# Linear attention and a routed expert layer in one kernel: the order of PE's and DVE's work around the last batch's ranks

**Trace summary.** The page is one execution under the profiler, slowest core; times in us unless marked ns, Lnnn a source line. Parts: engine busy times, 40 slices in busy tenths (PEclk is TensorE's granted clock), DMA queues, the critical chain, the costliest instruction groups (busy, mean ns, idle before and its releaser), DMA issues.

```text
span 108.1 us, 2599 instructions
## 1 busy us (share of the span) xinstructions
PE 91.4 (85%) x700; PEld 78.6 (73%) x700; DVE 70.9 (66%) x322; ACT 57.7 (53%) x179; POOL 56.4 (52%) x100
## 2 busy tenths in 40 slices
PE   4979999999899796989986985399999999999700
PEld 1438988888768682637976874399999999999600
DVE  5889767498798949597973935407777657754400
ACT  3155876758134415373843970545786757667400
POOL 6537758530775786733373177233553635455450
PEclk9999999999999999999999999759999999999997
DMA  1999999950001011152022155234101000010000
GB/s 64 344 286 371 363 290 291 343 126 0 25 25 50 25 34 50 50 128 46 5 73 83 26 135 136 74 97 103 32 30 49 24 24 7 15 43 21 0 0 0
DMA packets 12125, 10.52 MB, mean 97 GB/s; under 512 B 1472, under 2 KB 9920, under 8 KB 12112
## 3 DMA queue, kind: packets, MB, share of 16 engines
q1 hardware_dynamic: 10576, 7.82, 26.6%
q0 software_dynamic: 1248, 2.14, 6.0%
q10 hardware_dynamic: 288, 0.40, 1.1%
HBM read 7.68 MB, written 3.13 MB: 100 GB/s over the span
## 4 chain that ended last, share of the span: by engine, by line
PE 59%; DVE 10%; ACT 6%; another core or an unknown queue 5%; issue 5%; DMA 4%; POOLq 2%; POOL 1%; SPq 1%; ACTq 1%
PE psum L1315 19%; PE psum L1331 15%; PE psum L1117 4%; PE psum L1159 4%; DVE sc L727 3%; PE psum L1194 3%; DMA x_sb<-in_x_dram 2%; ACT hid L612 2%; PE psum L1300 2%; DVE zed L723 2%; PE psum L1176 2%; PE psum L1185 2%; DMA slot<-routed_rows 2%; PE psum L1137 2%
## 5 line engine op out<-in xcount | busy, mean ns | idle before, releaser
L422 POOL DMA_INDIRECT out_dram<-slot x23 | 22.6, 980 | 24.5 <-issue 10.7
L612 ACT ACTIVATE hid<-psum,b_sb 128x128 f32<-128x128 f32 x92 | 26.4, 370 | 11.5 <-PE psum L1315 10.2
L1315 PE MATMUL psum<-tT,w_st 128*128 128x128 f32 x184 | 25.3, 283 | 2.8 <-ACT tT L603 2.8
L1331 PE MATMUL psum<-w_sb,hid 128*128 x184 | 25.2, 282 | 1.2 <-issue 1.2
L1315 PEld LDWEIGHTS psum<-tT,w_st 128*128 128x128 f32 x184 | 23.1, 198 | 3.2 <-ACT tT L603 3.2
L1331 PEld LDWEIGHTS psum<-w_sb,hid 128*128 128x128 f32 x184 | 23.1, 198 | 1.7 <-issue 1.6
L414 POOL DMA_INDIRECT routed_rows<-rows,slot_at x16 | 16.1, 1008 | 12.1 <-issue 5.5
L990 DVE SCALAR_TENSOR_TENSOR slot<-psum,slot 128x128 f32<-128x128 f32 x23 | 8.1, 350 | 16.3 <-PE psum L1331 12.9
L1244 PE MATMUL psum<-ones_bf 128*128 128x512 bf16 x39 | 10.9, 421 | 1.5 <-DVE ones_bf L645 1.5
L603 ACT COPY tT<-psum 128x128 f32<-128x128 f32 x23 | 6.3, 274 | 7.7 <-remote 6.0
L954 DVE COPY w_st<-w_sb 128x512 f32 x17 | 7.2, 431 | 3.2 <-PE psum L1315 1.9
(11 more groups left out here) (203 smaller groups left out, 152.3 us busy)
## 6 DMA issues: line engine op xcount, KB each, us to landing
w_sb<-in_W_dram SPq DMA_DIRECT2D x2, 1024.0 KB, 8.1
w_sb<-in_W_dram SPq DMA_DIRECT2D x4, 512.0 KB, 9.9
slot<-routed_rows SPq DMA_DIRECT2D x23, 66.0 KB, 1.8
x_sb<-in_x_dram SPq DMA_DIRECT2D x3, 256.0 KB, 4.0
routed_rows<-pad_rows SPq DMA_DIRECT2D x1, 528.0 KB, 6.8
b_sb<-in_b_dram SPq DMA_DIRECT2D x1, 512.0 KB, 7.3
out_dram<-slot POOLq DMA_INDIRECT x23
w_sb<-in_wcat_dram ACTq DMA_DIRECT2D x1, 264.5 KB, 3.5
```

What stands on the lines that cost most here:

```text
L422: pool.indirect_dma_start(out=out_flat, out_offset=bass.IndirectOffsetOnAxis(ap=slot[:, i, NUMBER:NUMBER + 1].bitcast(U32), axis=0), in_=s ...
L612: act.activation(hid[:, i % 2, c, :], src[:, c * P:(c + 1) * P], ACT.Gelu, bias=b1_sb[:, bass.ds(expert[i] * FC + c, 1)]).then_inc(hid_s, 1)
L1315: last = pe.matmul(dst[:, c * P:(c + 1) * P], w1_st[:, i % W1_RING, c * P:(c + 1) * P], tT[:, i % RING, :], start=True, stop=True)
L1331: last = pe.matmul(y_ps[i % 2][:, 0:D], hid[:, i % 2, c, :], w2_sb[c][:].rearrange("p e d -> p (e d)")[:, bass.ds(expert[i] * D, D)], star ...
```

**Old kernel.**

| what | value |
|---|---|
| median of 3 runs | 110.36 us (109.86 to 112.68) |
| the profiled execution | 109.88 us, span 108.1 us |
| PE busy | 91.4 us (85%) |
| DVE, ACT, POOL busy | 70.9, 57.7, 56.4 us |
| mean granted TensorE clock | 0.978 |

**Reference program.**

```python
x = x + _L0_attn_ref(_layernorm(x), wq, bq, wk, bk, wv, bv, wo, bo)     # linear attention, 16 heads, elu(t) + 1
x = x + _L0_ffn_ref(_layernorm(x), Wr, W1, b1, W2, b2)
# _L0_ffn_ref:
router_probs = softmax(x @ Wr)
expert_idx = argmax(router_probs)
h = gelu(x @ w1 + bb1)          # per expert, 128 -> 512
out = p_max * (h @ w2 + bb2)    # of the chosen expert, 512 -> 128
```

**Modification.** On PE the first tile's `hidden(0)` goes ahead of the last `rank_sums`, and the last group of warming products goes between the first two transposes; most warming products are half as wide and the counts of three groups are doubled. PE reads the late tiles' experts ahead of the transpose that waits for late rows instead of behind it. On DVE the last batch's probability is worked out partly ahead of its rank, the reads of the late experts stand ahead of `normal_rows(6)` and the bias of tile 4 is added behind `normal_rows(7)`. On POOL the bound of each indirect DMA is a register that is set once, and the wait for the probability comes first.

```diff
-WARM_LAST = (2, 9, 2, 11, 4)
+WARM_LAST = (2, 18, 4, 22, 4)
...
+            last_row = pool.to_reg((E + 1) * REGION - 1)
+            last_token = pool.to_reg(TOK - 1)
+
             def scatter_rows(b, js):
+                pool.wait_ge(prob_s, b + 1)
                 pool.wait_ge(slot_at_s, b + 1)
-                pool.wait_ge(prob_s, b + 1)
...
-                        in_=rows[:, t, :], in_offset=None, bounds_check=(E + 1) * REGION - 1, oob_is_err=False)\
+                        in_=rows[:, t, :], in_offset=None, bounds_check=last_row, oob_is_err=False)\
...
-                    in_=slot[:, i, xs], in_offset=None, bounds_check=TOK - 1, oob_is_err=False)\
+                    in_=slot[:, i, xs], in_offset=None, bounds_check=last_token, oob_is_err=False)\
...
             def last_slots_and_probability():
                 b = B - 1
                 ts = tiles(b)
+                shifts(b)
+                dve.wait_ge(ex_s, b)
+                dve.tensor_scalar(ex[:, ts, :], ex[:, ts, :], -1.0, 1.0, ALU.mult, ALU.add).then_inc(exp_ch, 1)
+                dve.wait_ge(exp_ch, 1)
+                dve.reciprocal(ex[:, ts, :], ex[:, ts, :]).then_inc(exp_ch, 1)
                 dve.wait_ge(rk_mm, B)
                 dve.tensor_tensor(rk_m[:, ts, :], rk_ps[b].rearrange("p (j e) -> p j e", j=J),
                                   onehot[:, ts, :], ALU.mult).then_inc(rkm_s, 1)
-                dve.wait_ge(ex_s, b)
-                dve.tensor_scalar(ex[:, ts, :], ex[:, ts, :], -1.0, 1.0, ALU.mult, ALU.add).then_inc(exp_ch, 1)
+                dve.wait_ge(exp_ch, 2)
+                dve.tensor_scalar(ex[:, ts, :], ex[:, ts, :], 2.0, -1.0, ALU.mult, ALU.add).then_inc(exp_ch, 1)
                 dve.wait_ge(rkm_s, B)
                 dve.tensor_reduce(rank[:, ts], rk_m[:, ts, :], AX_X, ALU.add).then_inc(rank_s, 1)
-                dve.wait_ge(exp_ch, 1)
-                dve.reciprocal(ex[:, ts, :], ex[:, ts, :]).then_inc(exp_ch, 1)
+                dve.wait_ge(exp_ch, 3)
+                dve.tensor_reduce(exsum[:, ts], ex[:, ts, :], AX_X, ALU.add).then_inc(exsum_s, 1)
                 dve.wait_ge(rank_s, B)
                 dve.scalar_tensor_tensor(out=slot_at[:, ts], in0=first[:, ts], scalar=float(REGION), in1=rank[:, ts],
                                          op0=ALU.mult, op1=ALU.add).then_inc(slot_at_s, 1)
-                dve.wait_ge(exp_ch, 2)
-                dve.tensor_scalar(ex[:, ts, :], ex[:, ts, :], 2.0, -1.0, ALU.mult, ALU.add).then_inc(exp_ch, 1)
-                shifts(b)
-                dve.wait_ge(exp_ch, 3)
-                dve.tensor_reduce(exsum[:, ts], ex[:, ts, :], AX_X, ALU.add).then_inc(exsum_s, 1)
                 dve.wait_ge(exsum_s, J + b)
                 dve.reciprocal(rows[:, ts, PROB], exsum[:, ts]).then_inc(prob_s, 1)
...
-            normal_rows(EARLY + 1)
-            late(21)
-            dve.wait_ge(b2_in, 16)
-            add_bias(0, biased=False)
-            add_bias(1, biased=False)
-            add_bias(2, biased=False)
-            output_rows(3, biased=False)
-            add_bias(3, biased=False)
-            add_bias(4)
             dve.wait_ge(middle_expert, 1)
             expert += late_values(mybir.EngineType.DVE, EARLY)
             dve.wait_ge(late_expert, 1)
             expert += late_values(mybir.EngineType.DVE, EARLY + MIDDLE)
+            normal_rows(EARLY + 1)
+            late(21)
+            dve.wait_ge(b2_in, 16)
+            for i in range(3):
+                add_bias(i, biased=False)
+            output_rows(3, biased=False)
+            add_bias(3, biased=False)
             normal_rows(EARLY + MIDDLE)
+            add_bias(4)
...
-            def keep_warm(n, dst):
+            def keep_warm(n, dst, cols=BANK):
                 for _ in range(n):
-                    pe.matmul(dst, ones_bf[:, 0:P], ones_bf[:], start=True, stop=True)
+                    pe.matmul(dst[:, 0:cols], ones_bf[:, 0:P], ones_bf[:, 0:cols], start=True, stop=True)
...
-            keep_warm(WARM_LAST[1], warm2_ps)
+            keep_warm(WARM_LAST[1], warm2_ps, BANK // 2)
             scores_T(B - 1)
-            keep_warm(WARM_LAST[2], warm2_ps)
+            keep_warm(WARM_LAST[2], warm2_ps, BANK // 2)
...
-            keep_warm(WARM_LAST[3], warm2_ps)
+            keep_warm(WARM_LAST[3], warm2_ps, BANK // 2)
...
             slots_T(0)
+            keep_warm(WARM_LAST[4], warm2_ps, BANK // 2)
             slots_T(1)
-            keep_warm(WARM_LAST[4], warm2_ps)
+            hidden(0)
             rank_sums(B - 1)
-            hidden(0)
             for i in range(SLOT_TILES):
                 rows_late = i + 2 in (2, EARLY, EARLY + 1, EARLY + MIDDLE)
                 if i + 2 < SLOT_TILES and not rows_late:
                     slots_T(i + 2)
                 if i + 1 < SLOT_TILES:
                     hidden(i + 1)
+                if i + 2 == EARLY:
+                    pe.wait_ge(middle_expert, 1)
+                if i + 2 == EARLY + MIDDLE:
+                    pe.wait_ge(late_expert, 1)
+                if late_group(i + 2):
+                    expert += late_values(mybir.EngineType.PE, i + 2)
                 if rows_late:
                     slots_T(i + 2)
-                if i == EARLY:
-                    pe.wait_ge(middle_expert, 1)
-                if i == EARLY + MIDDLE:
-                    pe.wait_ge(late_expert, 1)
-                if late_group(i):
-                    expert += late_values(mybir.EngineType.PE, i)
                 down(i)
```

**Estimate beforehand.** From about 73 us on TensorE was taken as the bound, its end set by the start of tile 7's first product. The sum was 110.36 - 1.0, about 109.4 us, between 107.4 and 110.9.

**Effect.** Slower: a run takes 2.4% more time than it did.

| | kernel before | kernel after |
|---|---|---|
| median of 10 runs | 111.59 us (109.86 to 115.71) | 113.17 us (112.43 to 114.48) |
| ratio | | 1.0243, 95% interval 1.0195 to 1.0292 |
| the profiled execution | 109.88 us, span 108.1 | 113.58 us, span 111.8 |
| mean granted TensorE clock in it | 0.978 | 0.939 |

Some launches of a kernel come out over 1.5% above its quickest; the ratio leaves them out, so it is larger than that of the two medians, which is 1.014. By the ratio the change makes the kernel slower by 2.4%; the interval, 2.0 to 2.9%, lies wholly on the slower side.

What follows compares the result with a forecast made beforehand.

Steps and rivals of the forecast that it cites:

- The sum: Whole kernel: the 110.36 us of the kernel before less 1.0 us of gains, about 109.4 us.
- half-width warming: Warming products on TensorE: the same columns but for the last group, worth nothing.
- the start of tile 7's first product: On TensorE at 69.20 us, released by ScalarE's copy of the transpose: only moving this start moves the end.
- way to slower: ScalarE's stop at tile 7 lengthens by 1.5 us, TensorE's clock stays low longer: 112.8 us; slower by over 2%: 0.07.
- The gains that were counted: Savings on VectorE, GpSimd and the reads: tile 7's rows ready about 1.3 us sooner, about 1 us let through.
- the last batch's one-hot choice to its probability: On VectorE, work put ahead of the rank: probability some 0.3 us sooner, though `hidden(0)` puts the ranks 0.3 us later.
- GpSimd starts 0.64 us behind the probability: GpSimd's first scatter, 0.87 us behind the probability, moves along; one register less may give 0.05 to 0.1 us per scatter.
- The reads of experts: They cost VectorE 1.28 us before tile 7's rows, TensorE 0.60 us before tile 5's second product; both fall into waits.
- 1.0 us of the gains: Share reaching the end, as tile 7's transpose was done long before ScalarE copied it and ScalarE's program is unchanged.
- a pause of ScalarE with a cause of its own: ScalarE's 4.26 us stop before copying tile 7's transpose, no instruction named; if it shrinks and clock holds, 1.7 us more off.

**Why the prediction was wrong.**

The prediction was 109.4 us, from 107.4 to 110.9, most likely within 2% of the kernel before. The kernel measured 113.17 us against 111.59 before, and is slower by 2.4% by the ratio (interval 2.0 to 2.9%). The sum had started from 110.36, the median of three launches; that the kernel before came out at 111.59 over ten explains none of the miss.

**The main cause.** `scores_T(3)` is the four transposes of the last batch in the attention, which ScalarE copies for the next product. Doubling the number of warming products just ahead of it, from 9 to 18, while GpSimd runs the previous batch's train of four row scatters, makes its completion reach ScalarE about 3.5 us late. TensorE then stands idle from 44.5 to 48.2 us, its granted clock falls from 1.00 to 0.50, and the next products, `product_o(3)` and 22 warming products, run at that level. That is shown by edits of one part at a time. The kernel before with nothing but the narrow, doubled products measured 114.87 us against 110.66 (three launches from 114.5 up, one of 110.6); the kernel after with full-width products in half the numbers measured 110.22 against 110.66, and with the one group of 18 put back to 9 wide ones 110.48 against 111.14. With the scatters held until `scores_T(3)` was counted, and all 18 products left in, the copy started 0.04 us behind the transposes and the kernel measured 109.56 us against 111.1. GpSimd's own part of the change is not the cause: alone it measured 111.17 us against 110.66, with the copy 0.98 us late, and the kernel after without it measured 114.76, with the copy 3.53 us late.

**The step that failed.** The prediction priced the warming products in one sentence: half-width warming keeps the same columns and is worth nothing. The columns are the same, and on TensorE's own timeline the 18 products take the 2.1 us that the 9 took (2.13 and 2.11). Counting only busy time hid that they are twice as many instructions. That number is what matters beside early scatters: of products of 512 columns, 18 delayed the copy by 3.11 us and 9 by 0.31 to 0.98, and 18 of 256 columns by 3.53 to 3.54. Nine of 256 columns delayed it by 0.03, but with scatters that started as late as before, so that run does not separate width from number.

**Where the loss was sought.** It was right that the end is set by the start of tile 7's first product: that went from 69.20 to 73.29, and the span grew by 3.7 us. It was wrong to look only at the 20 us ahead of it. It took the attention's last products, from 40 to 48 us, as they were, since no row there showed a wait that the change would touch. Its way to slower had the right kind of event, a pause on ScalarE that no instruction accounts for, with 112.8 us, but at tile 7 and with 7 in 100; it came at `scores_T(3)`, 20 us earlier. That 112.8 lies near the 113.17 measured is luck: 1.5 us of pause on 110.36 make 111.9, and the other 0.9 had no working.

**The gains that were counted.** They are there, and small. With the rest of the change in place and the warming products at full width in half the numbers, the last batch's one-hot choice to its probability takes 1.88 us (50.61 to 52.49) where it took 2.35 (49.47 to 51.82), and GpSimd starts 0.64 us behind the probability instead of 0.87. The reads of experts no longer hold up tile 7's rows or tile 5's second product: neither row has idle time before it in the kernel after, where it was 1.28 and 0.60 us. The kernel with full-width products measured 110.22 us against 110.66, a difference within the scatter of the launches (109.67 to 111.09, and 108.36 to 115.21). The prediction let 1.0 us of the gains through.

**How to read such a gap.** A product's recorded end does not say when another engine hears of it. The Trainium skill states this in Perfetto Trace Analysis, "Summary: the profiler window per engine type": for TensorE the reported end is an estimate, and the propagation of the semaphore is hidden. The trace agrees: the transposes end at 44.04 and the engine that waits for them alone starts at 47.58. The kernel before has the same kind of gap twice, later on: the transpose of tile 4 ends at 55.35 and is copied at 58.43, that of tile 7 ends at 64.61 and is copied at 68.89.

```profile
55.08 0.27 PE L1300 MATMUL psum<-ident,hb 128*128 128x128 f32 x1
...
58.43 0.27 ACT L603 COPY tT<-psum 128x128 f32<-128x128 f32 x1 [1.70 <-remote]
...
64.31 0.30 PE L1300 MATMUL psum<-ident,hb 128*128 128x128 f32 x1
...
67.05 0.99 POOL L422 DMA_INDIRECT out_dram<-slot  x1 [0.43 <-issue]
```

GpSimd scatters through both, and the copies start 0.81 and 0.85 us after the last scatter of the train ends (57.62 and 68.04). At `scores_T(3)` it is alike: in the four kernels with a gap of over 3 us the copy starts 1.0 to 1.4 us after the last of the four scatters ends. That the late completion waits for the train's end is suggested by this and not shown. The prediction met tile 7's row and took it for a pause of ScalarE with a cause of its own. It was a sign that TensorE's completions can arrive late while GpSimd scatters.

**A rival that the trace rules out.** TensorE fetches its instructions during the run, and the change adds some, so a block of instructions that came late could have held it up. The Trainium skill describes this in Runtime: NRT & Kernel Launch, "Instruction fetch mechanics": blocks of 16 KiB, at a cost that is mostly hidden. The trace shows instruction blocks on queues q8 (six in the whole run, 0.10 MB, as before) and q14, but none between 44.1 and 47.5 us; the next comes at 47.68, when ScalarE's copy has already started. The only queues that moved data in that stretch of the kernel after:

```profile
q1 hardware_dynamic: 249, 0.12, 20.8%
q0 software_dynamic: 69, 0.16, 13.6%
```

**What stays open.** Shown are the two ingredients, the number of products ahead and the scatters. By what path they meet no run shows, nor whether the transposes themselves end late or only word of them does, as their recorded ends are estimates. When the scatters fall seems to matter too: with 9 full-width products and the scatters from 41.6 to 41.9 us on, the copy was 0.31, 0.68 and 0.98 us late in three kernels; with 9 products and scatters from 42.2 us on, 0.03 in two. Why the scatters start at 41.6 with 18 products and GpSimd's program as before, where it was 42.2, is open. The effect is also not certain in each launch: with the doubled products alone, one launch of four took 110.6 us, and with 18 wide ones one of four took 111.2. Each gap is read from one launch; the kernel before had launches of 114.38, 115.21 and 115.71 us without a trace, and whether those had the late completion is not known. Both kernels have two more late completions, at 58 and 69 us before and at 64 and 73 us after; whether holding scatters would remove them was not tried.

**What to carry to other kernels.**

Warming products are not free just because they end before the next real product. Where GpSimd scatters at the same time, keep their number small ahead of a product that another engine waits for: for the same columns, take few wide ones and not many narrow ones. When an engine starts microseconds after the recorded end of the only product it waits for, look for what GpSimd is scattering at that time, and try to let the critical completion go first: here one wait, which held four scatters back, turned a loss of 2.4% against the kernel before into a gain of 1.8% (interval 0.8 to 2.8%). Check a change of "fillers" by that gap in the trace, and not by busy time.

**What the runs showed of the hardware.**

- A TensorE completion reached ScalarE 3.11 to 3.54 us after the product's recorded end in four kernels (18 products ahead, scatters from 41.6 to 41.7 us on), 0.31 to 0.98 us in three (9 products, scatters from 41.6 to 41.9 on), and 0.03 to 0.04 us in three (9 products with scatters from 42.2 or 42.4 on, or 18 with the scatters held back).
- An indirect scatter of 128 rows keeps GpSimd for 0.97 us, and the scatters of batch 2 follow each other every 1.28 us; the bound in a register leaves the 0.30 us between them as it was (42.19 to 43.47 before, 43.02 to 44.30 after).
- TensorE stood without work for 3.7 us, and its next products ran at a granted clock of 0.50, its lower level of 1.2 GHz. `product_o(3)` took 2.02 us for eight products instead of 1.09 there, and 22 warming products of 256 columns 4.19 us instead of 2.56.
